# Moving the slot computation of a router one slot later in an attention and mixture-of-experts kernel

## The chip, the cores and the metric

The kernel runs on one core of a Trainium2 chip. The metric is the device time of one execution in microseconds, the median of the runs shown.

## What is computed

One transformer layer on 8 batches of 512 tokens with 256 channels, in float32: causal attention with 16 heads and rotary embedding behind a layer norm, then a mixture of 8 experts with top-2 routing and a capacity per expert and batch, both with a residual. Cut to the part that the change touches:

```python
def _get_expert_inputs(x, logits, expert_capacity):      # one batch
    top_k_logits, expert_indices = jax.lax.top_k(logits, K)
    expert_probs = jax.nn.softmax(top_k_logits, axis=-1)
    ei = jnp.swapaxes(expert_indices, 0, 1).ravel()
    one_hot = jax.nn.one_hot(ei, E, dtype=jnp.int32)
    pos = jnp.cumsum(one_hot, axis=0) * one_hot - 1       # place of a token in its expert's queue
    ...
    buf = jnp.zeros((E, expert_capacity, Cc), x.dtype)
    expert_inputs = buf.at[ei.ravel(), pos.ravel()].add(xr)

x = x + attention(layernorm(x))
x = x + experts(layernorm(x))
```

## The kernel before

The kernel has two stages, the attention stage for about 570 us and the expert stage behind it. The attention stage is a software pipeline over batches b, cut into 4 groups g of 4 heads and 8 slots u; a place in it is written (g, u), or (b, g, u). Each engine has its own program: a `body_slot(b, g, u)` that emits whatever this engine does in that slot, in the order of its `if` lines, and a `body(b)` that runs through all 32 slots. Batches 0, 1, 7 and 8 are written out; batches 2 to 6 are one loop body, in which wait counts come from a register. Engines meet through semaphores only, so an engine runs its list in order, as early as its waits let it. The parts of one batch stand in the pipeline apart from each other: in pipeline step b, the scores are those of batch b, the projections and the rotary embedding those of batch b + 1, and the routing and the token scatters those of batch b - 2, so routing runs in steps 2 to 9 and rotary work in steps up to 6.

What stands around the change:

- TensorE in each slot computes scores (`pass1`, L407 and L410), the transposed scores of an earlier group (`pass2`, L424 to L436) and, in some slots, one piece of other work in the one PSUM bank `misc`. `pass1` of slot u waits for the maximum of slot u - 2. The piece of (2, 3) is the transposition "A" (L453) of the attention output; the piece of (2, 4) is the V product "V" (L77), which waits until VectorE has divided the transposed output and so freed `misc`.
- VectorE in each slot takes the maximum over the scores (L796). In (2, 1) it also copies the next V from SBUF to SBUF (L801), adds the two halves of the rotary embedding of part 2 (the "rotary sum", L824) and, in the routing steps, runs part 1 of `slots` (the "slot chain", L742 to L751): from the positions it makes the slot numbers and `put_at`, the addresses of the scatters, in seven small operations, the second of which (L743) is the comparison with the capacity and the third (L745) the minimum. In (2, 4) it takes a reciprocal (L759) and divides the attention output (L763).
- GpSimd in (2, 1) adds the output bias to the residual (`xr`, L956). In (2, 2) it computes the cosine product of the last rotary part (L937) and splits part 2 into a high and a low half (L949 and L952), once the rotary sum of part 2 is there. It also issues the 8 indirect DMAs of a batch that scatter token rows (L966), two at each place of `SCATTER_AT`; the first of them waits for the addresses (`put_done`).
- Steps 8 (from (2, 2) on) and 9 don't run in `body`; the table `LATE_SLOTS` tells at which point of the expert stage each engine runs them.

Inside VectorE's `body_slot` the order of one slot is: maximum (L796), copy of V (L801), slot chain (L742 to L751), rotary sum (L824). Inside GpSimd's it is: cosine product (L937), split (L949, L952), residual (L956), scatters (L966).

Of the kernel before, what the change touches and what calls it, by code (L numbers as in the profile page):

```python
# [67 lines left out]
def there(b, first, last):  # L68

    return not isinstance(b, int) or first <= b <= last  # L70
# [33 lines left out]
def attention_phase(nc, d, rt, block, outer):  # L104
# [11 lines left out]
    with ctx:  # L116
# [552 lines left out]
        def _(dve):  # L669
# [57 lines left out]
            def probabilities(chain, b):  # L727
                wait(dve, ex_done, b - 1)
                pr = rt["prob"][:, bass.ts(b - 2, TT * K)].rearrange("p (t k) -> p t k", k=K)
                chain(V.tensor_scalar(dlt[:], ex[:], 1.0, None, ALU.add))  # L730
                chain(V.reciprocal(dlt[:], dlt[:]))
                chain(V.tensor_copy(pr[:, :, 0], dlt[:]))
                chain(V.tensor_tensor(pr[:, :, 1], ex[:], dlt[:], ALU.mult))

            def slots(chain, b, part):
                if part == 0:
                    wait(dve, pf_done, b - 1)
                    V.tensor_tensor(posm[:], misc[:, 0:TT * K * E].rearrange("p (t k e) -> p t k e", t=TT, k=K),
                                    onehot[:], ALU.mult).then_inc(pf_out, 1)
                    return  # L740
                dve.wait_ge(pf_out, b - 1)
                chain(V.reduce_sum(pos[:], posm[:], AXX))  # L742
                chain(V.tensor_scalar(over[:], pos[:], float(CAP - 1), float(NSLOT), ALU.is_gt, ALU.mult))  # L743

                chain(V.tensor_scalar(pos[:], pos[:], float(CAP - 1), base[:, 0:1], ALU.min, ALU.add))  # L745
                chain(V.scalar_tensor_tensor(slot_f[:], picked[:].rearrange("p k t -> p t k"), -float(EROWS),
                                             pos[:], ALU.mult, ALU.add))
                chain(V.tensor_copy(rt["slot"][:, bass.ts(b - 2, TT * K)], slot_f[:].rearrange("p t k -> p (t k)")))
                V.tensor_tensor(put_at[:].rearrange("p (t k) -> p t k", k=K), slot_f[:], over[:], ALU.add)\  # L749
                    .then_inc(put_done, 1)  # L750
                chain(V.tensor_scalar(base[:], base[:], float(CAP), None, ALU.add))  # L751

            def body_slot(chain, b, g, u):
# [55 lines left out]
                    normalise(xn, x_in, mv1, rs1, xn_done)  # L809
                if (g, u) == (2, 6) and there(b, 2, 9):  # L810
                    probabilities(chain, b)
                if (g, u) == (2, 1) and there(b, 2, 9):
                    slots(chain, b, 1)
                if (g, u) in ((1, 3), (1, 6), (2, 0), (2, 5)) and there(b, -1, 6):
                    n = ((1, 3), (1, 6), (2, 0), (2, 5)).index((g, u))
# [19 lines left out]
            def body(b):  # L835
                chain = Chain(b)
                for g, u in before_late(b):
                    body_slot(chain, b, g, u)
                    if isinstance(b, int) and (b, g, u) in FIRST_SPLIT_AT:
                        rt["split_first_hi"](dve, FIRST_SPLIT_AT.index((b, g, u)))  # L840
                return chain if not there(b, -1, 7) else chain.k
# [3 lines left out]
            chain = Chain(0)  # L845
            V.memset(wr[:], 0.0).then_inc(wr_set, 1)
            body_slot(chain, -1, 0, 0)
            body_slot(chain, -1, 0, 5)

            def split_lo(i):  # L850
# [46 lines left out]
        def _(pool):  # L897
# [19 lines left out]
                        step(G.tensor_tensor(y, y, a, ALU.mult))  # L917
                G.tensor_tensor(y, y, a, ALU.mult).then_inc(done, 1)

            SCATTER_AT = ((2, 1), (2, 3), (2, 4), (2, 6))  # L920
            NEWTON = 13

            def body_slot(b, g, u):
# [30 lines left out]
                if (g, u) == (2, 1) and there(b, 1, 8):  # L954
                    wait(pool, ld_xr, 16 * b)
                    G.tensor_tensor(xr[:], xr[:], bo_all[:].unsqueeze(1).to_broadcast([P, TT, C]), ALU.add)\  # L956
                        .then_inc(xr_done, 1)
                if (g, u) in SCATTER_AT and there(b, 2, 9):
                    for n in range(2):
                        scatter(b, 2 * SCATTER_AT.index((g, u)) + n)  # L960

            def scatter(b, n):

                if n == 0:
                    wait_apart(pool, put_done, b - 1, pool_passed)
                G.indirect_dma_start(out=rt["tok"], out_offset=bass.IndirectOffsetOnAxis(ap=put_at[:, n:n + 1], axis=0),  # L966
                                     in_=hn[:, n // K, :], in_offset=None, bounds_check=NSLOT - 1, oob_is_err=False)\
                    .then_inc(st_tok, 16)
# [56 lines left out]
def first_weights(nc, d, rt, outer):  # L1025
# [35 lines left out]
    def split_first_lo(pool, j):  # L1061
# [11 lines left out]
    "pe": {-2: ((8, 2, 3), (8, 2, 5), (8, 2, 6)), -1: ((8, 3, 1), (8, 3, 2)),  # L1073
           4: ((9, 0, 1),), 5: ((9, 0, 2),), 6: ((9, 0, 4),), 7: ((9, 0, 5),), 9: ((9, 1, 5),)},
    "act": {-2: ((8, 2, 2), (8, 2, 6), (8, 2, 7)), 4: ((9, 0, 2),), 5: ((9, 0, 3),), 6: ((9, 0, 5),), 9: ((9, 1, 4),)},
    "dve": {-2: ((8, 2, 4),), -1: ((8, 3, 2), (8, 3, 3), (8, 2, 6)), 3: ((8, 3, 7),), 7: ((9, 0, 6),), 8: ((9, 1, 1), (9, 1, 2)),
            9: ((9, 1, 6), (9, 2, 1)), 10: ((9, 2, 6),)},
    "pool": {-1: ((8, 2, 3), (8, 2, 4), (8, 2, 6)), 0: ((8, 3, 4),),
             9: ((9, 2, 1), (9, 2, 3), (9, 2, 4), (9, 2, 6))},
}  # L1080


# [549 lines left out]
```

## Time and profile before

| | us |
|---|---|
| median of 3 runs | 1324.61 (1323.38 to 1328.28) |
| the profiled execution's own time | 1323.68 |
| its span, first to last instruction | 1321.8 |
| TensorE busy | 1218.9 (92%) |
| VectorE busy | 731.9 (55%) |
| GpSimd busy | 698.6 (53%) |
| ScalarE busy | 496.5 (38%) |

The profile's views are read so: a table of waits gives for each engine which line waited for which other, in total, how often and the longest; a time line gives the instructions of one engine in order, and in brackets how long the engine stood idle before one and what ended that; a table of stretches gives the busy time of each engine and the granted clock of TensorE, 1.00 being 2.4 GHz and 0.50 being 1.2 GHz; the chain of work that ended last gives runs of instructions that followed each other. Time lines show ends that overlap with the next start by about 0.1 us, since instructions of an engine are pipelined.

### The profile page before, as it was taken

The numbers are of one execution on the slowest core, as the hardware profiler recorded it, in microseconds if no ns is written. First come the engines' busy times: TensorE is split into PE (matmuls) and PEld (weight loads), VectorE is DVE, ScalarE is ACT, GpSimd is POOL, SyncE is SP. The second block draws the span as 40 slices with busy tenths as digits, with TensorE's granted clock in tenths as the row PEclk, the third lists the DMA queues.
The fourth block names the chain that finished last, engine by engine and source line by source line (L and its number), as shares of the span: only waits on it lengthen the run. The fifth ranks groups of instructions, "written<-read, shape, count | busy, mean of one in ns | idle before, by whom it ended". The sixth has DMA issues, their size and how long they took to land.

```text
span 1321.8 us, 25801 instructions
## 1 busy us (share of the span) xinstructions
PE 1218.9 (92%) x8360; PEld 1011.7 (77%) x8360; DVE 731.9 (55%) x1512; ACT 496.5 (38%) x988; POOL 698.6 (53%) x984
## 2 busy tenths in 40 slices
PE   3699999999999999988999999999999999999960
PEld 3466666666666666668899999999999999999950
DVE  5677777777777776655434343333433333433555
ACT  2145454545454545543233332233332333322310
POOL 4234335353535261576657666566675566751675
PEclk9699999999999999988999999999999999999975
DMA  5766745454545455350223111131211222101367
GB/s 134 207 232 177 226 101 166 99 164 101 160 102 161 100 154 113 125 180 30 80 65 105 57 65 61 66 99 66 65 57 66 74 95 65 57 29 33 101 200 240
DMA packets 82333, 147.86 MB, mean 112 GB/s; under 512 B 9263, under 2 KB 59832, under 8 KB 78142
## 3 DMA queue, kind: packets, MB, share of 16 engines
q1 hardware_dynamic: 64576, 111.37, 29.4%
q0 software_dynamic: 7936, 26.60, 5.9%
q10 hardware_dynamic: 9728, 8.67, 2.1%
q8 instruction: 56, 0.92, 0.3%
q14 instruction: 37, 0.30, 0.1%
HBM read 93.05 MB, written 53.61 MB: 111 GB/s over the span
## 4 chain that ended last, share of the span: by engine, by line
PE 48%; DVE 1%; POOL 1%; issue 1%; DMA 0%; POOLq 0%; DVEq 0%
PE ps L77 47%; PE ps L1266 1%; DVE raw L1429 1%; POOL wg_hi L1546 1%; POOL wf_hi L1546 1%; DMA wg_hi<-slot_outputs,slot_all 0%; POOLq L1574 0%; DVE al L1419 0%; DVE ah L1410 0%; DVE xl L1334 0%; DVEq L1574 0%; POOLq L1546 0%; POOL wp_lo L1546 0%; DVE o_sb L1444 0%; DVE gated L1457 0%
## 5 line engine op out<-in xcount | busy, mean ns | idle before, releaser
L1493 POOL TENSOR_TENSOR al<-hid,ah 128x384 fp32r<-128x384 f32 (+1 forms) x176 | 188.0, 1068 | 233.5 <-DVE ah L1410 233.5
L1362 ACT ACTIVATE fc<-ps,b_fc 128x384 f32<-128x384 f32 (+1 forms) x192 | 115.7, 602 | 452.5 <-PE ps L77 452.5
L1457 DVE SCALAR_TENSOR_TENSOR gated<-ps,b_gate,fc 128x384 f32<-128x384 f32 (+1 forms) x192 | 123.3, 642 | 238.7 <-PE ps L77 224.3
L796 DVE TENSOR_REDUCE mx<-ps 128x2 f32<-128x256 f32 (+3 forms) x256 | 205.9, 817 | 44.8 <-PE ps L410 43.3
L410 PE MATMUL ps<-kst,qst 65*128 65x256 f32 (+2 forms) x512 | 149.1, 374 | 0.0
L579 ACT ACTIVATE probs<-ps 128x512 f32<-128x512 f32 (+1 forms) x256 | 125.3, 541 | 58.3 <-PE ps L436 56.3
L1444 DVE TENSOR_TENSOR o_sb<-ps,b_proj 128x256 f32<-128x256 f32 x80 | 33.9, 424 | 177.5 <-PE ps L77 177.5
L571 ACT ACTIVATE probs<-ps 128x256 f32<-128x256 f32 (+1 forms) x128 | 62.7, 491 | 150.9 <-PE ps L427 150.4
L937 POOL TENSOR_TENSOR rope_c<-qk_b,rope_table 128x512 f32<-128x512 f32 x32 | 42.6, 1332 | 130.1 <-ACT qk_b L607 130.0
L77 PE MATMUL ps<-xh,wg_hi 128*128 128x384 f32 (+1 forms) x384 | 103.6, 351 | 0.0
L1351 ACT ACTIVATE hid<-gated 128x384 f32<-128x384 f32 (+1 forms) x192 | 102.7, 535 | 1.4 <-DVE gated L1457 1.4
L77 PE MATMUL ps<-xh,wg_lo 128*128 128x384 f32 (+1 forms) x384 | 103.1, 350 | 0.0
L77 PE MATMUL ps<-xl,wg_hi 128*128 128x384 f32 (+1 forms) x384 | 102.6, 348 | 0.0
L436 PE MATMUL ps<-qst,kst 66*128 66x512 f32 (+1 forms) x256 | 101.7, 449 | 0.0
L447 PE MATMUL ps<-probs,v_sb 128*32 128x512 f32 (+3 forms) x1024 | 95.4, 444 | 0.2
L77 PE MATMUL ps<-wp_hi,ah 128*128 128x256 f32 (+1 forms) x640 | 89.8, 283 | 2.8 <-DVE al L1419 2.8
L77 PE MATMUL ps<-xh,wf 128*128 128x384 f32 (+1 forms) x384 | 89.1, 354 | 0.4 <-issue 0.4
L77 PE MATMUL ps<-wp_lo,ah 128*128 128x256 f32 (+1 forms) x640 | 89.4, 282 | 0.0
L77 PE MATMUL ps<-wp_hi,al 128*128 128x256 f32 (+1 forms) x640 | 89.2, 282 | 0.0
L1410 DVE CAST ah<-hid 128x384 fp32r<-128x384 f32 (+1 forms) x192 | 87.8, 457 | 1.0 <-ACT hid L1351 1.0
L966 POOL DMA_INDIRECT slot_tokens<-hn,put_at x64 | 65.9, 1030 | 40.5 <-DVE put_at L749 24.2
L77 PEld LDWEIGHTS ps<-wp_hi,ah 128*128 128x128 f32 (+1 forms) x640 | 83.3, 186 | 3.5 <-issue 3.2
(181 smaller groups left out, 2575.6 us busy)
## 6 DMA issues: line engine op xcount, KB each, us to landing
qk_parts<-hilo SPq DMA_DIRECT2D x32, 512.0 KB, 2.8
qst<-qk_parts SPq DMA_DIRECT2D x64, 256.0 KB, 4.8
kst<-qk_parts SPq DMA_DIRECT2D x64, 256.0 KB, 5.2
slot_tokens<-zeros POOLq DMA_DIRECT2D x12, 816.0 KB, 6.3
rows<-slot_tokens SPq DMA_DIRECT2D x24, 384.0 KB, 3.8
slot_outputs<-o_sb SPq DMA_DIRECT2D x72, 128.0 KB, 1.7
raw<-in_wf SPq DMA_DIRECT2D x8, 1024.0 KB, 5.3
raw<-in_wg SPq DMA_DIRECT2D x8, 1024.0 KB, 7.2
```

Source lines behind the costliest of these rows:

```text
L77: last = nc.tensor.matmul(out, w, x, start=(i == 0), stop=(i == len(terms) - 1))
L410: last = mm(bank, qst[0:MROW, g, h, bass.ts(i, P)], kst[0:MROW, g, h, 0:width], start=False, stop=True, skip_group_check=True)
L436: mm(ps[:, S2 + hh, 0:T - q0], kst[0:ROWS, g, h, bass.ts(j, P)], qst[0:ROWS, g, h, q0:T], start=False, stop=True, skip_group_check=True).t ...
L447: last = mm(pvb[32 * h:32 * h + 32, P * j:T], v_sb[:, j, GH * g + h, :], probs[:, j % 2, h, P * j:T], start=(j == 0), stop=(j == TT - 1))
L579: A(probs[:, j % 2, 2 * pr + hh, P * j:T], ps[:, S2 + hh, P * j - q0:T - q0], ACT.Exp, scale=float(DH) ** -0.5).then_inc(exp_done, 1)
L796: V.reduce_max(mx[:, g % 2, i, 2 * pr:2 * pr + 2], both[:, :, 0:P * (i + 1)], AXX)\
L966: G.indirect_dma_start(out=rt["tok"], out_offset=bass.IndirectOffsetOnAxis(ap=put_at[:, n:n + 1], axis=0), in_=hn[:, n // K, :], in_offset ...
L1351: A(hid[:, hc % 2, 0:width], gated[:, hc % 2, 0:width], ACT.Silu).then_inc(hid_done, 1)
L1362: A(fc[:, hc % 2, 0:width], ps[:, FC + hc % 2, 0:width], ACT.Identity, bias=b_fc[:, e, hc:hc + 1]).then_inc(fc_out, 1)
L1410: V.tensor_copy(ah[:, (8 * n + hc) % RING, 0:width], hid[:, hc % 2, 0:width]).then_inc(ah_done, 1)
L1457: V.scalar_tensor_tensor(gated[:, hc % 2, 0:width], ps[:, GATE + hc % 2, 0:width], b_gate[:, e, hc:hc + 1], fc[:, hc % 2, 0:width], ALU.ad ...
L1493: G.tensor_tensor(al[:, at, 0:width], hid[:, hc % 2, 0:width], ah[:, at, 0:width].bitcast(F32), ALU.subtract).then_inc(al_done, 1)
```

## The change

Part 1 of `slots` moves from (2, 1) to (2, 2) on VectorE, and the first pair of scatters from (2, 1) to (2, 2) on GpSimd. The table of late slots follows: step 8 now has its slot (2, 2) among the late ones of VectorE and GpSimd, and step 9 names (2, 2) in place of (2, 1). The whole diff:

```diff
@@ -809,7 +809,7 @@
                     normalise(xn, x_in, mv1, rs1, xn_done)
                 if (g, u) == (2, 6) and there(b, 2, 9):
                     probabilities(chain, b)
-                if (g, u) == (2, 1) and there(b, 2, 9):
+                if (g, u) == (2, 2) and there(b, 2, 9):
                     slots(chain, b, 1)
                 if (g, u) in ((1, 3), (1, 6), (2, 0), (2, 5)) and there(b, -1, 6):
                     n = ((1, 3), (1, 6), (2, 0), (2, 5)).index((g, u))
@@ -917,7 +917,7 @@
                         step(G.tensor_tensor(y, y, a, ALU.mult))
                 G.tensor_tensor(y, y, a, ALU.mult).then_inc(done, 1)
 
-            SCATTER_AT = ((2, 1), (2, 3), (2, 4), (2, 6))
+            SCATTER_AT = ((2, 2), (2, 3), (2, 4), (2, 6))
             NEWTON = 13
 
             def body_slot(b, g, u):
@@ -1073,10 +1073,10 @@
-    "dve": {-2: ((8, 2, 4),), -1: ((8, 3, 2), (8, 3, 3), (8, 2, 6)), 3: ((8, 3, 7),), 7: ((9, 0, 6),), 8: ((9, 1, 1), (9, 1, 2)),
-            9: ((9, 1, 6), (9, 2, 1)), 10: ((9, 2, 6),)},
-    "pool": {-1: ((8, 2, 3), (8, 2, 4), (8, 2, 6)), 0: ((8, 3, 4),),
-             9: ((9, 2, 1), (9, 2, 3), (9, 2, 4), (9, 2, 6))},
+    "dve": {-2: ((8, 2, 2), (8, 2, 4)), -1: ((8, 3, 2), (8, 3, 3), (8, 2, 6)), 3: ((8, 3, 7),), 7: ((9, 0, 6),), 8: ((9, 1, 1), (9, 1, 2)),
+            9: ((9, 1, 6), (9, 2, 2)), 10: ((9, 2, 6),)},
+    "pool": {-1: ((8, 2, 2), (8, 2, 3), (8, 2, 4), (8, 2, 6)), 0: ((8, 3, 4),),
+             9: ((9, 2, 2), (9, 2, 3), (9, 2, 4), (9, 2, 6))},
```

On VectorE, in the loop body of batches 2 to 6, at the seam of the slots (2, 1) and (2, 2): the copy of V, then what now stands between it and the first operation of the slot chain (the register rows compute a wait's count).

```order
 L57 REGISTER_ALU
 L801 COPY v_sb<-v_next 128x64x16
+L824 TENSOR_TENSOR rope_s<-rope_c,rope_s 128x512
+L57 REGISTER_ALU
+L796 TENSOR_REDUCE mx<-ps 128x2
 L742 TENSOR_REDUCE pos<-posm 128x8
 L676 REGISTER_ALU
```

The rotary sum and the maximum of (2, 2) have moved ahead of the slot chain, which they followed before.

On GpSimd, in the same loop body, directly behind the residual add (L956): the scatters, the cosine product and the split.

```order
 L57 REGISTER_ALU
-L966 DMA slot_tokens<-hn,put_at 9792x256 x2
-L57 REGISTER_ALU
-L937 TENSOR_TENSOR rope_c<-qk_b,rope_table 128x512
-L949 TENSOR_SCALAR hilo<-rope_s 128x512
-L952 TENSOR_TENSOR hilo<-rope_s,hilo 128x512
-L966 DMA slot_tokens<-hn,put_at 9792x256 x6
+L937 TENSOR_TENSOR rope_c<-qk_b,rope_table 128x512
+L949 TENSOR_SCALAR hilo<-rope_s 128x512
+L952 TENSOR_TENSOR hilo<-rope_s,hilo 128x512
+L57 REGISTER_ALU
+L966 DMA slot_tokens<-hn,put_at 9792x256 x8
```

The first two scatters, with their wait for the addresses, have moved behind the cosine product and the split, so all eight now stand in one row.

## Rows read from the trace of the kernel before

**Rows 1.** The page, part 1: busy us, share of the span and instructions.

```profile
PE 1218.9 (92%) x8360; PEld 1011.7 (77%) x8360; DVE 731.9 (55%) x1512; ACT 496.5 (38%) x988; POOL 698.6 (53%) x984
```

**Rows 2.** Table of waits, TensorE: us in total, times, longest us.

```profile
PE ps L407 <- DVE mx L796: 5.7, 7, 1.0
...
PE ps L77 <- DVE attn L763: 1.0, 6, 0.2
```

**Rows 3.** Time line of VectorE in batch 3: start us, us, engine, line, operation.

```profile
263.61 2.54 DVE L801 COPY v_sb<-v_next 128x1024 f32<-128x1024 f32 x1
266.07 0.21 DVE L742 TENSOR_REDUCE pos<-posm 128x8 f32<-128x64 f32 x1
266.31 0.17 DVE L743 TENSOR_SCALAR over<-pos 128x8 f32<-128x8 f32 x1
...
267.56 0.69 DVE L824 TENSOR_TENSOR rope_s<-rope_c,rope_s 128x512 f32<-128x512 f32 x1
...
269.65 0.42 DVE L763 TENSOR_TENSOR attn<-ps,rden 128x256 f32<-128x256 f32 x1
```

**Rows 4.** Time line of TensorE in batch 3.

```profile
268.91 0.29 PE L407 MATMUL ps<-causal_bf,ident_bf 128*128 128x128 bf16 x2 [0.96 <-DVE mx L796]
...
270.13 0.50 PE L77 MATMUL ps<-wv_hi,xnT_hi 128*128 128x256 f32 x2 [0.17 <-DVE attn L763]
```

**Rows 5.** Time line of GpSimd in batch 3.

```profile
262.77 2.83 POOL L956 TENSOR_TENSOR xr<-xr,bo_all 128x1024 f32<-128x1024 f32 x1
268.37 1.07 POOL L966 DMA_INDIRECT slot_tokens<-hn,put_at  x1 [2.78 <-DVE put_at L749]
...
270.75 1.30 POOL L937 TENSOR_TENSOR rope_c<-qk_b,rope_table 128x512 f32<-128x512 f32 x1
```

**Rows 6.** Time line of VectorE in batch 7.

```profile
525.01 0.69 DVE L801 COPY v_sb<-v_next 128x1024 f32<-128x1024 f32 x1 [0.75 <-PE ps L447]
...
528.67 0.26 DVE L759 RECIPROCAL rden<-ps 128x16 f32<-128x16 f32 x1 [0.38 <-PE ps L453]
```

**Rows 7.** Time line of VectorE in batch 1.

```profile
130.12 2.55 DVE L801 COPY v_sb<-v_next 128x1024 f32<-128x1024 f32 x1
132.60 1.77 DVE L824 TENSOR_TENSOR rope_s<-rope_c,rope_s 128x512 f32<-128x512 f32 x1
134.29 1.27 DVE L796 TENSOR_REDUCE mx<-ps 128x2 f32<-128x512 f32 x2
...
135.76 0.42 DVE L763 TENSOR_TENSOR attn<-ps,rden 128x256 f32<-128x256 f32 x1
```

**Rows 8.** Time line of GpSimd in batch 1.

```profile
132.09 1.73 POOL L937 TENSOR_TENSOR rope_c<-qk_b,rope_table 128x512 f32<-128x512 f32 x1
134.45 0.62 POOL L949 TENSOR_SCALAR hilo<-rope_s 128x512 fp32r<-128x512 f32 x1 [0.64 <-DVE rope_s L824]
135.16 1.28 POOL L952 TENSOR_TENSOR hilo<-rope_s,hilo 128x512 fp32r<-128x512 f32 x1
```

**Rows 9.** Time line of VectorE in batch 8.

```profile
569.95 1.57 DVE L743 TENSOR_SCALAR over<-pos 128x8 f32<-128x8 f32 x1
```

**Rows 10.** Time line of GpSimd in batch 8.

```profile
566.94 4.55 POOL L1063 TENSOR_TENSOR wp_lo<-raw,wp_hi 128x2048 fp32r<-128x2048 f32 x1 [3.58 <-DVE wp_hi L1059]
```

**Rows 11.** Time line of TensorE, two longer waits.

```profile
67.83 0.60 PE L467 MATMUL ps<-consts_sb,mx 128*4 128x128 f32 x4 [1.59 <-DVE mx L796]
...
642.76 0.81 PE L77 MATMUL ps<-xh,wf_hi 128*128 128x456 f32 x2 [2.06 <-DVE xl L1334]
```

**Rows 12.** Table of stretches: length, busy us (instructions) per engine, PEclk, DMA share, GB/s.

```profile
70.20:73.40 3.20, 3.20 (x13) 2.09 (x12) 2.95 (x5) 1.13 (x3) 1.12 (x2) 0.54 0.44 169
264.00:290.00 26.00, 24.73 (x181) 16.24 (x180) 19.74 (x44) 11.55 (x23) 16.11 (x18) 1.00 0.62 188
...
643.70:646.80 3.10, 3.10 (x10) 2.69 (x9) 0.00 (x0) 1.05 (x2) 0.22 (x1) 0.54 0.02 5
```

**Rows 13.** The chain that ended last: start us, us, what.

```profile
642.76 17.74 PE ps L77 x108
...
695.99 21.13 PE ps L77 x144
```

## The prediction, made before the change was run

> **What bounds the kernel now.** I read the page first: TensorE is busy 92% of the span [rows 1], and in the attention batch read below its granted clock is full [rows 12]. So time is won or lost here only where TensorE stands still, or runs at the lower clock. The table of waits tells where it stands still for VectorE: 5.7 us in 7 waits for a maximum and 1.0 us in 6 waits for the divided attention output, both at lines of the change's neighbourhood [rows 2]. Then I read the time lines of one loop batch (batch 3; batches 2 to 6 run the same loop body) around slot (2, 2). VectorE has no idle bracket from the copy of V at 263.61 to the division that ends at 269.65 + 0.42 = 270.07 us: it is late, and TensorE waits for it [rows 3]. TensorE waits 0.96 us for the maximum of (2, 2), does the scores of slot (2, 4), waits 0.17 us for the division and starts the V product at 270.13, 0.06 us behind the division's end [rows 4]. GpSimd finishes the residual add at 262.77 + 2.83 = 265.60 and then idles 2.78 us for the addresses; the cosine product comes behind two scatters, at 270.75 [rows 5]. VectorE is late because its copy took 2.54 us here. In batch 7, where GpSimd runs nothing beside it, it took 0.69 us [rows 3, 6].
>
> **The change part by part.** On VectorE seven small operations of slots() move behind the rotary sum of (2, 1) and the maximum of (2, 2). From the sum over pos at 266.07 to the next start at 267.56 they take 1.49 us [rows 3]. Nothing is added, so by VectorE's order alone the division, behind both blocks, ends when it did; only the maximum of (2, 2) comes earlier. TensorE would then lose its wait of 0.96 us at slot (2, 4) and find the same 0.96 us in front of the V product. The swap alone is worth nothing.
>
> What is not neutral is GpSimd's order. The first pair of scatters, and with it the wait for the addresses, goes behind the cosine product and the two halves of the split of part 2 at (2, 2). These three large operations now start where GpSimd used to idle, beside VectorE's late block. Batch 1 has no routing, and its GpSimd order (residual add, cosine product, two halves) is already that of the change, so it shows what they do. The cosine product starts at 132.09, right behind the residual add. VectorE's waiting copy goes first, but the rotary sum behind it then takes 1.77 us in place of 0.69 and ends at 134.37, 0.55 us after the cosine product (132.09 + 1.73 = 133.82) [rows 3, 7, 8]. It was held until the cosine product let go. The split follows, its second half at 135.16 [rows 8].
>
> - *Held rotary sum.* In batch 1 the division ends 135.76 + 0.42 = 136.18, which is 6.06 us after the start of the copy [rows 7]. With the slot chain put in it is 6.06 + 1.49 = 7.55. In batch 3 before it is 270.07 - 263.61 = 6.46. So the division, and the V product with it, comes 1.09 us later.
> - *Held slot chain.* The pair of maxima in batch 1 starts at 134.29 and takes 1.27 [rows 7], so the chain starts at about 134.9 on that clock and its second operation at 135.15, just when the second half of the split (135.16 to 136.44) begins. Whether operations of eight columns are held too is shown in batch 8: the comparison of slots(), 0.17 us in batch 3, took 1.57 us under GpSimd's weight split and ended at 571.52, next to that split's end at 571.49 [rows 3, 9, 10]. So one of the chain's operations waits for 136.44: 1.0 us if the comparison slips in first, 1.2 us if not. Bounds 0 and 1.28 (a whole half). I take 1.1, which is what the overlap of the rows gives.
> - Sum per batch: 1.09 + 1.1 = 2.2 us, in the five batches 2 to 6: **11.0 us**. TensorE's waits here go from 1.13 to about 3.3 us a batch, at least 2.4 of it in one piece before the V product.
> - *The clock.* A longer wait can cost more than its length. Two waits of TensorE of 1.59 and 2.06 us, at 66.2 and 640.7, were each followed by a stretch at the lower level (0.54 over 70.2 to 73.4 and over 643.7 to 646.8, edges included: 1.2 GHz), while the wait of 0.96 us in batch 3 was not (1.00 over 264 to 290) [rows 11, 12]. The wait that I forecast is longer than all three. Price of one such stretch: the 108 matmuls from 642.76 took 17.74 us, 144 of the same line at full clock 21.13, so 108 would be 15.85: 1.9 us [rows 13]. Bounds 0 and 1.9 a batch. I take 1.2, since the stretch may begin while TensorE still waits and need not come in each batch: 5 x 1.2 = **6 us**.
> - The Trainium skill ("TensorE: Matmul & The Clock Gate", Rules for kernel authors) warns of a throughput drop only for idle gaps longer than the one forecast here. By it the clock would hold, and the sum would be 11 us and not 17.
> - *Batches 7, 8, 9.* Batch 7 has no rotary work; its division waited 0.38 us for TensorE, not the other way [rows 6], and the chain keeps its length: 0. In batches 8 and 9 the moved pieces keep their neighbours but for a branch: 0.
> - *Scatters and stores.* In the loop the first scatters start some 3 us later and run without a gap, so all eight end about as before. The cosine product and the split's store on SP come earlier; their next readers (the last rotary sum at (2, 7), the next batch's stacks) showed no wait worth a row. Put at 0. What waits on GpSimd behind the addresses is now only scatters, so its idle 2.78 us a batch [rows 5] goes and buys nothing.
>
> Sum: 11 + 6 = 17 us. The profiled execution took 1323.68 us, 0.9 under the median of 1324.61; against the median the sum gives 1341.6, against the profiled run 1340.7. I say **1341 us**.
>
> **The rivals.**
> - *Stall without the clock* (11 us, 1335.6): the wait goes in two pieces, or the gate lets it pass. For it: six waits of 0.96 or less passed. Against: the two falls above.
> - *Half the stall* (5.5 us, 1330, or 1333 to 1336 with some falls): only the rotary sum is held and the chain slips between GpSimd's operations, since the split's second half may itself have to wait. Against it: the held comparison of batch 8.
> - *Not slower.* The point that decides is which goes first on VectorE's and GpSimd's common ground, the cosine product or the rotary sum. If the cosine product started only behind the sum (its input late, or GpSimd slow to pass its wait in the loop, where the count comes from a register), sum and chain would run as before and the swap alone would be left: 1324.6. If the earlier maximum also bought TensorE its 1.13 us a batch, 5.6 us would be gained: 1319. For it: the maximum is what TensorE waits for longest. Against: the V product waits for the division, which can't come earlier behind a VectorE without idle time, and in batch 1 the cosine product did start first.
> - *More than forecast*: two of the chain's operations held and a fall in each batch, 5 x (2.5 + 1.9) = 22 us, 1347.
>
> **How the numbers follow.** About 0.5% (6.6 us) is what a measurement of this kernel can tell from no change: under 1318 is faster, over 1331.2 slower. Chances: forecast (1337 to 1345) 0.58; stall without the clock (1332 to 1337) 0.20; half the stall 0.09, of which half is under 1331; not slower 0.08, of which 0.01 is under 1318; more 0.05. Slower therefore 0.88, same 0.11, faster 0.01. The range reaches from the half stall at 1331 to the upper case at 1347 and leaves about 0.15 outside.
>
> **What would show it.** Right: in batches 2 to 6 the rotary sum behind the copy takes about 1.77 us and not 0.69; one of the comparison and the minimum of slots() takes 1.1 to 1.4 us; the division ends about 8.6 us after the start of the copy; TensorE's wait for the maximum shrinks to near 0.5 and its wait for the division grows from 0.17 to 2.5 us or more; the granted clock drops behind it. Batch 7 and everything from the transition on keep their length. Wrong: a rotary sum of 0.69 us, or a V product that starts where it did. If the wait grows by 2.2 us and the time by only 11, the clock term was mine alone.

## The result and the profile after

The change makes the kernel slower: a median of 1345.69 us (1341.37 to 1349.06, 6 runs) against 1324.89 (1321.84 to 1328.28, 6 runs), a ratio of 1.0161 with a 95% interval of 1.0140 to 1.0182. The profiled execution spans 1343.0 us, 21.2 more than before. One run of the fifth experiment below (1692.2 us) and one of the kernel before beside it (1387.51 us) were slow at a lower mean granted clock, 0.65 and 0.83 where the others have 0.96; the medians given there count them, the ratio leaves them out.

The page, part 1, answers to [rows 1], and its row of the granted clock (tenths, in 40 slices of the span) shows a new pattern:

```profile
PE 1226.3 (91%) x8360; PEld 1016.2 (76%) x8360; DVE 743.3 (55%) x1512; ACT 496.5 (37%) x988; POOL 698.4 (52%) x984
...
PEclk9689999989898989989899999999999999999985
```

TensorE runs the same 8360 matmuls, and an 8 stands in the clock's row about every second slice of the loop: once in each of the batches 3 to 6. The table of waits of TensorE answers to [rows 2]:

```profile
PE ps L77 <- DVE attn L763: 14.1, 6, 2.8
...
PE ps L407 <- DVE mx L796: 3.9, 8, 0.6
```

The wait for the maximum shrank, as the change's order suggests. The wait for the division, 0.2 us at most before, is now 2.8 us. VectorE's time line of batch 3 answers to [rows 3]:

```profile
268.59 2.54 DVE L801 COPY v_sb<-v_next 128x1024 f32<-128x1024 f32 x1
271.05 1.77 DVE L824 TENSOR_TENSOR rope_s<-rope_c,rope_s 128x512 f32<-128x512 f32 x1
...
273.57 0.17 DVE L743 TENSOR_SCALAR over<-pos 128x8 f32<-128x8 f32 x1
273.78 1.26 DVE L745 TENSOR_SCALAR pos<-pos,base 128x8 f32<-128x8 f32 x1
...
276.83 0.42 DVE L763 TENSOR_TENSOR attn<-ps,rden 128x256 f32<-128x256 f32 x1
```

The rotary sum takes 1.77 us in place of 0.69 and the minimum 1.26 in place of 0.23; the division ends 276.83 + 0.42 - 268.59 = 8.66 us after the copy's start, 6.46 before. GpSimd's time line of the same batch answers to [rows 5] and shows what runs beside the two:

```profile
270.53 1.74 POOL L937 TENSOR_TENSOR rope_c<-qk_b,rope_table 128x512 f32<-128x512 f32 x1
...
273.74 1.27 POOL L952 TENSOR_TENSOR hilo<-rope_s,hilo 128x512 fp32r<-128x512 f32 x1
276.65 1.06 POOL L966 DMA_INDIRECT slot_tokens<-hn,put_at  x1 [1.65 <-DVE put_at L749]
```

The cosine product ends at 272.27 and the rotary sum 0.55 us later; the split's second half ends at 275.01 and the minimum at 275.04. TensorE's time line answers to [rows 4]:

```profile
273.47 0.29 PE L407 MATMUL ps<-causal_bf,ident_bf 128*128 128x128 bf16 x2 [0.55 <-DVE mx L796]
...
277.31 0.79 PE L77 MATMUL ps<-wv_hi,xnT_hi 128*128 128x256 f32 x2 [2.78 <-DVE attn L763]
```

Its two waits are 3.33 us together, 1.13 before. The first pair of the V product takes 0.79 us and not 0.50, and the table of stretches (length, then busy us of the five rows of engines, granted clock, DMA share, GB/s) tells why:

```profile
200.00:212.00 12.00, 8.65 (x55) 5.14 (x55) 9.79 (x19) 2.07 (x4) 8.20 (x8) 0.86 0.35 129
...
276.50:283.10 6.60, 5.79 (x28) 4.09 (x28) 4.08 (x9) 0.60 (x1) 4.97 (x5) 0.52 0.36 133
283.30:340.40 57.10, 56.53 (x436) 36.86 (x435) 43.02 (x95) 29.89 (x61) 18.96 (x41) 1.00 0.48 122
```

From 276.50, 0.8 us before the wait ends, TensorE has its lower level, 1.2 GHz, for 6.6 us, and works in 5.79 of them. In batch 2 the stretch is about half as long: a mean of 0.86 over the 12 us around that batch's V product is what 3.4 us at half the clock make.

### The profile page after: what moved, and what is told of

The parts are those of the page before. It is cut to its first block, busy times and chain, and to the rows that moved or that the text cites. A ratio compares the mean times of both kernels' runs of the same rounds, so it can differ in the third digit from the quotient of the medians.

```text
span 1343.0 us, 25801 instructions
## 1 busy us (share of the span) xinstructions
PE 1226.3 (91%) x8360; PEld 1016.2 (76%) x8360; DVE 743.3 (55%) x1512; ACT 496.5 (37%) x988; POOL 698.4 (52%) x984
## 4 chain that ended last, share of the span: by engine, by line
PE 47%; POOL 1%; DVE 1%; issue 1%; DMA 0%; POOLq 0%; DVEq 0%
PE ps L77 46%; PE ps L1266 1%; DVE raw L1429 1%; POOL wf_hi L1546 1%; POOL wg_hi L1546 1%; DMA wg_hi<-slot_outputs,slot_all 0%; POOLq L1574 0%; POOL wp_lo L1546 0%; DVE al L1419 0%; DVE ah L1410 0%; DVE xl L1334 0%; DVEq L1574 0%; POOLq L1546 0%; DVE o_sb L1444 0%; DVE gated L1457 0%
## 5 line engine op out<-in xcount | busy, mean ns | idle before, releaser
L410 PEld LDWEIGHTS ps<-kst,qst 65*128 65x128 f32 x512 | 82.2, 202 | 2.4
```

Source lines behind the costliest of these rows:

```text
L410: last = mm(bank, qst[0:MROW, g, h, bass.ts(i, P)], kst[0:MROW, g, h, 0:width], start=False, stop=True, skip_group_check=True)
```

## The experiments

The theory: GpSimd's cosine product and split, moved ahead of the scatters' wait, hold VectorE's rotary sum and slot chain; TensorE's two waits, together, grow by 2.2 us a batch, and its clock falls at the longer one, before the V product. The rivals: VectorE's own order is the cause; only one of the two holds counts; the second half of the loss sits elsewhere than in the clock.

**VectorE's half alone.** Against the change:

```diff
-            SCATTER_AT = ((2, 2), (2, 3), (2, 4), (2, 6))
+            SCATTER_AT = ((2, 1), (2, 3), (2, 4), (2, 6))
```

with the late slots of GpSimd as before.

> VectorE's half of the change alone: the slot chain stands behind the rotary sum and the maximum of (2, 2), GpSimd keeps the order of before (residual add, first two scatters, cosine product, split). Theory (the loss comes from what GpSimd runs beside VectorE's late block, not from VectorE's order): in batches 2 to 6 the rotary sum takes 0.69 us again and the slot chain 1.5 us, the division ends about 6.5 us after the start of the copy of V, TensorE's wait for the maximum is gone and about 1.1 us stand before the V product; 1325 us, the clock full in the loop. GpSimd's split comes about 1.2 us later than before and can hold the sine product of (2, 5) for up to 1.2 us, so up to 0.5 us a batch may be lost behind it: 1325 to 1328. Rival (VectorE's order is the cause: the late chain delays the division or the scatters): most of the 21 us, 1338 to 1346.

Measured: 1329.27 us (9 runs) against 1324.22 of before in the same session, ratio 1.0043 (1.0027 to 1.0059). The large loss is gone, but some 5 us stay, a little over the range I gave. Rows of VectorE, GpSimd and TensorE in batch 4, from their time lines:

```profile
340.21 0.42 DVE L763 TENSOR_TENSOR attn<-ps,rden 128x256 f32<-128x256 f32 x1
...
344.66 1.55 DVE L819 TENSOR_TENSOR rope_s<-rope_s,rope_table 128x512 f32<-128x512 f32 x1
...
344.38 1.28 POOL L952 TENSOR_TENSOR hilo<-rope_s,hilo 128x512 fp32r<-128x512 f32 x1
...
340.69 0.50 PE L77 MATMUL ps<-wv_hi,xnT_hi 128*128 128x256 f32 x2 [1.39 <-DVE attn L763]
349.73 0.60 PE L467 MATMUL ps<-consts_sb,mx 128*4 128x128 f32 x4 [0.93 <-DVE mx L796]
```

The division ends 6.55 us after the copy's start at 334.08, as before to 0.1 us: the order alone leaves it in place. But the addresses are ready later, so the split comes later and now holds the sine product of (2, 5), 1.55 us in place of 0.69, and 0.93 us of it reach TensorE as a new wait at (3, 0). Batches 2, 5 and 6 have this wait too (0.93 to 1.09 us); in batch 3 it is missing, but there the clock falls behind the V product (0.59 over 272.7 to 276.1). The residue is thus a third hold in four of the five batches; the last experiment tests that.

**GpSimd's half alone.** Against the change, the slot chain goes back to (2, 1), with VectorE's late slots as before:

```diff
-                if (g, u) == (2, 2) and there(b, 2, 9):
+                if (g, u) == (2, 1) and there(b, 2, 9):
                     slots(chain, b, 1)
```

> GpSimd's half of the change alone: the first two scatters behind the cosine product and the split, VectorE in the order of before (copy of V, slot chain, rotary sum, maximum). Theory: the cosine product starts right behind the residual add and now holds an operation of the slot chain for about 1.05 us; the rotary sum comes when GpSimd has run dry and takes 0.69 us; the split runs beside operations that read PSUM and holds nothing. The division ends about 7.5 us after the start of the copy, TensorE waits 2.2 us a batch in place of 1.13: 5.4 us for five batches without the clock, 1330; with falls of the clock behind that wait up to 1343. Rival (it takes VectorE's order too): 1325 us.

Measured: 1329.47 us (10 runs), ratio 1.0038 (1.0018 to 1.0057). Batch 3, VectorE, GpSimd and TensorE:

```profile
268.50 1.00 DVE L743 TENSOR_SCALAR over<-pos 128x8 f32<-128x8 f32 x1
...
270.58 0.69 DVE L824 TENSOR_TENSOR rope_s<-rope_c,rope_s 128x512 f32<-128x512 f32 x1
...
272.67 0.42 DVE L763 TENSOR_TENSOR attn<-ps,rden 128x256 f32<-128x256 f32 x1
...
267.75 1.73 POOL L937 TENSOR_TENSOR rope_c<-qk_b,rope_table 128x512 f32<-128x512 f32 x1
272.20 1.27 POOL L952 TENSOR_TENSOR hilo<-rope_s,hilo 128x512 fp32r<-128x512 f32 x1
...
271.93 0.28 PE L407 MATMUL ps<-causal_bf,ident_bf 128*128 128x128 bf16 x2 [1.80 <-DVE mx L796]
```

Now the comparison is held until the cosine product ends (269.48 and 269.50), and the rotary sum is free. The split's second half runs beside the division, which reads PSUM and takes its usual 0.42 us. The division ends 7.29 us after the copy's start at 265.80, 0.83 later than before and 0.2 earlier than expected. So either half alone costs some 5 us and both together 21: only the two new orders together put both the rotary sum and the chain beside GpSimd's large operations.

**The split one slot later.** Against the change:

```diff
-                if (g, u) in ((1, 5), (2, 0), (2, 2), (2, 7)) and not first and there(b, 0, 6):
-                    n = ((1, 5), (2, 0), (2, 2), (2, 7)).index((g, u))
+                if (g, u) in ((1, 5), (2, 0), (2, 3), (2, 7)) and not first and there(b, 0, 6):
+                    n = ((1, 5), (2, 0), (2, 3), (2, 7)).index((g, u))
```

> The change with one more move on GpSimd: the split of rotary part 2 goes from (2, 2) to (2, 3), behind the first two scatters. Theory: the rotary sum is still held by the cosine product (1.77 us), the slot chain is not held (1.5 us), the division ends about 7.55 us after the start of the copy (8.7 in the change), TensorE's wait for the division is about 1.7 us (2.8 in the change). That takes 5.5 us off the sum of stalls; whether the clock still falls behind a wait of 1.7 us is open: 1330 if it never falls, up to 1341 if it falls in each batch. Rival (the held chain costs nothing, the rotary sum is all): no gain over the change, 1345.

Measured: 1338.88 us (4 runs), ratio 1.0110 (1.0073 to 1.0147), between the two ends. Batch 3 of VectorE and TensorE, then the table of stretches around the V product of batches 2 to 6:

```profile
268.49 1.77 DVE L824 TENSOR_TENSOR rope_s<-rope_c,rope_s 128x512 f32<-128x512 f32 x1
...
271.22 0.23 DVE L745 TENSOR_SCALAR pos<-pos,base 128x8 f32<-128x8 f32 x1
...
273.25 0.42 DVE L763 TENSOR_TENSOR attn<-ps,rden 128x256 f32<-128x256 f32 x1
...
273.73 0.80 PE L77 MATMUL ps<-wv_hi,xnT_hi 128*128 128x256 f32 x2 [1.76 <-DVE attn L763]
...
200.00:212.00 12.00, 9.68 (x68) 6.89 (x67) 8.95 (x23) 2.99 (x6) 7.25 (x8) 0.86 0.24 88
270.00:282.00 12.00, 9.69 (x56) 6.91 (x55) 8.09 (x19) 2.35 (x5) 7.43 (x8) 0.72 0.26 96
341.00:353.00 12.00, 9.68 (x68) 7.09 (x67) 9.05 (x23) 3.10 (x6) 7.31 (x8) 0.86 0.25 92
413.00:425.00 12.00, 10.28 (x60) 7.01 (x60) 8.14 (x17) 3.16 (x6) 8.86 (x9) 0.72 0.29 107
484.00:496.00 12.00, 9.88 (x77) 6.64 (x75) 10.04 (x21) 5.06 (x10) 8.88 (x9) 1.00 0.42 134
```

Without the split beside it the chain is free and the division ends 7.64 us after the copy's start at 266.03, against 8.66 in the change: the held chain is worth 1.0 us a batch, the held rotary sum the other 1.2. The rival by which the rotary sum is all falls. The clock still falls in four of the five batches.

**The wait filled with matmuls.** Against the change, in TensorE's body:

```diff
+                        if (g, u) == (2, 4) and not isinstance(b, int):
+                            wait(pe, exp_done, tiles2(s - 2, 5, 0) - 2)
+                            for _ in range(10):
+                                mm(ps[:, S2 + 1, :].rearrange("p (h k) -> p h k", h=4), ident_bf[:],
+                                   later_bf[:].unsqueeze(1).to_broadcast([P, 4, P]), start=True, stop=True,
+                                   skip_group_check=True)
                         if (g, u) in PIECES:
                             piece(b, g, u)
```

> The change, with ten matmuls of 512 columns put into TensorE's wait before the V product in batches 2 to 6; they write a PSUM bank that the next scores overwrite, and nothing reads them. They fill about 2.1 of the 2.8 us. Theory (the wait costs 11 us as such and the rest of the 21 us is TensorE running at the lower clock behind it): the wait and its place stay, the granted clock stays at 1.00 over the loop, 1336 us, about 10 us under the change. Rival (the other 10 us are lost elsewhere, in the scatters, the stores or the tail): 1345 or more.

Measured: 1333.74 us (6 runs), ratio 1.0072 (1.0047 to 1.0096). TensorE in batch 3, the stretch behind it, and the copies of V on VectorE in batches 2, 3, 4 and 7 (their line is L807 here):

```profile
269.73 2.33 PE L543 MATMUL ps<-later_bf,ident_bf 128*128 128x512 bf16 x10
272.68 0.51 PE L77 MATMUL ps<-wv_hi,xnT_hi 128*128 128x256 f32 x2 [0.61 <-DVE attn L769]
...
271.50:278.20 6.70, 6.09 (x48) 4.35 (x47) 5.71 (x10) 1.66 (x4) 4.96 (x5) 1.00 0.41 154
...
194.61 2.54 DVE L807 COPY v_sb<-v_next 128x1024 f32<-128x1024 f32 x1
...
263.94 2.54 DVE L807 COPY v_sb<-v_next 128x1024 f32<-128x1024 f32 x1
...
333.28 2.54 DVE L807 COPY v_sb<-v_next 128x1024 f32<-128x1024 f32 x1
...
534.18 0.69 DVE L807 COPY v_sb<-v_next 128x1024 f32<-128x1024 f32 x1 [0.75 <-PE ps L447]
```

With useless work in the wait the V product starts no earlier, yet the clock stays at 1.00, and the kernel is 0.9% faster than the change (1.0161 against 1.0072, about 12 us). The batch takes 69.34 us from copy to copy, before it took 67.12 and in the change 71.83 (next two fences). So this batch loses 2.22 us to the wait itself and 2.49 to the clock. Over the five batches, from the copy of batch 2 to that of batch 7, it is 534.18 - 194.61 = 339.57 us here, 525.01 - 196.49 = 328.52 before and 548.81 - 197.71 = 351.10 in the change: 11.05 us for the waits and 11.53 for the clock.

Before, batches 2 and 4 (batch 3 began at 263.61, batch 7 at 525.01):

```profile
196.49 2.54 DVE L801 COPY v_sb<-v_next 128x1024 f32<-128x1024 f32 x1
...
330.73 2.54 DVE L801 COPY v_sb<-v_next 128x1024 f32<-128x1024 f32 x1
```

After, batches 2, 4 and 7 (batch 3 began at 268.59):

```profile
197.71 2.54 DVE L801 COPY v_sb<-v_next 128x1024 f32<-128x1024 f32 x1
...
340.42 2.54 DVE L801 COPY v_sb<-v_next 128x1024 f32<-128x1024 f32 x1
...
548.81 0.69 DVE L801 COPY v_sb<-v_next 128x1024 f32<-128x1024 f32 x1 [0.75 <-PE ps L447]
```

**The residual add behind the rotary sum.** Against the kernel before; the order of VectorE is not touched, and GpSimd's late slots are those of the change:

```diff
-            SCATTER_AT = ((2, 1), (2, 3), (2, 4), (2, 6))
+            SCATTER_AT = ((2, 2), (2, 3), (2, 4), (2, 6))
...
+                if (g, u) == ((2, 2) if there(b, 1, 6) else (2, 1)) and there(b, 1, 8):
+                    if there(b, 1, 6):
+                        wait_apart(pool, rope_done, 4 * b + 4 + 3, pool_passed)
+                    wait(pool, ld_xr, 16 * b)
+                    G.tensor_tensor(xr[:], xr[:], bo_all[:].unsqueeze(1).to_broadcast([P, TT, C]), ALU.add)\
+                        .then_inc(xr_done, 1)
                 if (g, u - 1) in Q_AT and there(b, -1, 6):
...
-                if (g, u) == (2, 1) and there(b, 1, 8):
-                    wait(pool, ld_xr, 16 * b)
-                    G.tensor_tensor(xr[:], xr[:], bo_all[:].unsqueeze(1).to_broadcast([P, TT, C]), ALU.add)\
-                        .then_inc(xr_done, 1)
```

> The version that the theory recommends: VectorE in the order of before; on GpSimd the residual add, in batches 1 to 6, goes from (2, 1) to (2, 2) and waits there for the rotary sum, followed by the cosine product, the split and then all scatters. So GpSimd runs nothing beside VectorE's copy, slot chain and rotary sum, and its large operations run beside VectorE's operations on PSUM. Theory: the copy of V takes 0.68 us and not 2.54, the chain 1.5, the rotary sum 0.69; the division is ready before TensorE needs it and the 1.13 us of waits a batch (0.7 in batch 1) go: 1324.9 - 5 x 1.13 - 0.7 = 1318.5 us, ratio 0.995. Rival (TensorE then waits for something else here, such as the maximum or the rotary parts that come later): 1325 us; slower if the later add or the later split holds the sine product of (2, 5).

Measured: 1317.32 us (11 runs) against 1324.10, ratio 0.9950 (0.9932 to 0.9969): faster than both kernels, by the amount expected. Batch 3 of VectorE, and the add on GpSimd:

```profile
260.89 0.68 DVE L801 COPY v_sb<-v_next 128x1024 f32<-128x1024 f32 x1
...
262.97 0.69 DVE L824 TENSOR_TENSOR rope_s<-rope_c,rope_s 128x512 f32<-128x512 f32 x1
...
265.16 0.26 DVE L759 RECIPROCAL rden<-ps 128x16 f32<-128x16 f32 x1 [0.30 <-PE ps L453]
...
264.01 2.37 POOL L937 TENSOR_TENSOR xr<-xr,bo_all 128x1024 f32<-128x1024 f32 x1 [3.93 <-DVE rope_s L824]
```

The copy takes 0.68 us, and VectorE, late before, now waits 0.30 us for TensorE. The add waits 3.93 us, which nobody needs.

**The change with GpSimd's wait in front.** Against the change:

```diff
+                if (g, u) == (2, 2) and there(b, 2, 6):
+                    wait_apart(pool, put_done, b - 1, pool_passed)
                 if (g, u - 1) in Q_AT and there(b, -1, 6):
```

> The change, and GpSimd in batches 2 to 6 waits for the addresses already in front of the cosine product of (2, 2); its order is that of the change (residual add, cosine product, split, all scatters). So the cosine product and the split start only behind VectorE's rotary sum, maximum and slot chain. Theory: rotary sum 0.69 us and chain 1.5 us as in VectorE's half alone, and no sine product is held behind them, since the split ends some 2.4 us earlier than there; the 0.93 us wait for a maximum at (3, 0) and the held sine products of the first experiment are gone. 1324 to 1326 us, the same as before within a quarter of a per cent. Rival (VectorE's order costs the 4 to 5 us of the first experiment by itself): 1329 us.

Measured: 1322.60 us (12 runs) against 1324.46, ratio 0.9997 (0.9980 to 1.0014). Batch 3 of VectorE and GpSimd, then TensorE's waits:

```profile
266.58 0.68 DVE L824 TENSOR_TENSOR rope_s<-rope_c,rope_s 128x512 f32<-128x512 f32 x1
...
268.22 0.23 DVE L745 TENSOR_SCALAR pos<-pos,base 128x8 f32<-128x8 f32 x1
...
269.48 1.26 POOL L939 TENSOR_TENSOR rope_c<-qk_b,rope_table 128x512 f32<-128x512 f32 x1 [3.38 <-DVE put_at L749]
...
PE ps L77 <- DVE attn L763: 7.1, 6, 1.4
...
PE ps L467 <- DVE mx L796: 1.6, 1, 1.6
```

With both of the change's moves kept and only GpSimd made to idle, the 21 us are gone. The waits at (3, 0) are gone too (one other, of 1.6 us, is left), so in those four batches the residue of the first experiment was the held sine product. The early maximum is worth nothing: TensorE's 0.96 us before it have become part of the 1.4 us before the V product.

## Why the prediction was right

- *Range and direction.* 1341 us were forecast in 1331 to 1347, and 1345.69 were measured: slower, as forecast, with a cost term that was too small. The time lies just outside the forecast's own band of 1337 to 1345 and nearer to the rival *more than forecast* (1347, chance 0.05), which had the fall in each batch right and its two held operations wrong. That it lies inside the range is in part luck: the loop alone lost 22.6 us in the profiles, which on the median before would be 1347.5.
- *The swap alone is worth nothing.* Right, shown by the last experiment at 0.9997, to 0.2% either way. The first experiment alone would not have shown it, since it moved the split onto the sine product.
- *The held rotary sum.* 1.77 us forecast from batch 1 [rows 7], 1.77 measured in the five batches, and the cosine product did start right behind the residual add in the loop as in batch 1. The rival of the late cosine product falls.
- *The held slot chain.* 1.1 us taken, from an operation of eight columns that batch 8 showed held [rows 9, 10]. Measured 1.0 (8.66 against 7.64 us with the split moved away); the comparison slipped in first and the minimum was held, the cheaper of the two cases given.
- *The stall.* 2.2 us a batch and 11 us in all; measured, with the clock kept up, 2.22 in batch 3, 11.05 over the five batches, and a ratio of 1.0072 (9.5 us). TensorE's two waits came to 3.33 us, 3.3 forecast.
- *The clock.* This term was mis-sized: 1.2 us a batch were taken between 0 and 1.9, and 2.49 were measured in batch 3, about 11.5 us over the five batches and not 6. A fall came in each batch, and in batches 3 to 6 the lower level stayed for 6.6 us and more, while the price was read from places where it stayed for half of that [rows 12, 13]. Batch 2, whose stretch was as short as those, lost only 1.5 us to it (70.88 from copy to copy, less 67.12 and the 2.2 of the waits). The upper bound failed with it: it took one such stretch for the longest. The trace of the kernel before has a longer one, at the end of a wait of 3.13 us: granted clock 0.50 over 575.28 to 578.69 and 0.56 on to 582.10.
- *The rule on the clock.* "TensorE: Matmul & The Clock Gate" of the Trainium skill (Why this matters for your kernels) warns only of longer idle gaps; the prediction cites the rule under another heading. That shorter ones pass, as the prediction read it, the measurement decides against: the clock fell at the wait of 2.78 us in each of the five batches, and at waits of 1.76 in four of five.
- *GpSimd's idle time.* Partly wrong: it did not go, but shrank from 2.78 to 1.65 us, and bought nothing, as said. The last scatter ended about as before against the batch's start.
- *Batches 7 to 9.* From the copy of batch 7 (548.81 us) to the end the kernel takes 794.2 us, 796.8 before: no loss there. In the eight profiles of this document that stretch takes 793.7 to 798.6 us, so the 2.6 us less are within its scatter.

Why one operation holds another is told here as far as these traces show it: VectorE's operations that read two tensors in SBUF, or copy or scale from SBUF to SBUF, ended next to the end of GpSimd's operation (0.02 to 0.56 us behind it), and those that read PSUM kept their length beside it. The Trainium skill ("SBUF — State Buffer", Who interferes with whom) describes that as a port pair of the two engines that one instruction holds to its end; the rows agree, down to the 0.17 us comparison that takes 1.00.

## What to carry to other kernels

Where VectorE and GpSimd share a stretch, the order of GpSimd's work is part of VectorE's critical path: put large GpSimd operations beside VectorE's operations on PSUM, and let GpSimd idle beside its copies and two-input operations, small ones too. A wait that looks like waste can be what keeps the two apart; here taking it away cost 21 us, and putting one in (the last two experiments) won them back or gained 0.5%. When a change lengthens a wait of TensorE, price the clock behind it as well: filling the wait with useless matmuls measures that price in one run.

## What was not expected of the hardware

The clock's fall depends on more than the length of the wait, and it is not the same in each batch. Waits of 1.4 us before the V product were followed by the lower level in one batch of five, in the first experiment and again in the last (where it is the one batch that took 68.73 us in place of 67.2), waits of 1.80 for the maximum in two of five, waits of 1.76 with another 0.55 about 2.8 us earlier in four of five, and 2.78 in all five. Rows of the second experiment, batches 2 and 3, where the same wait of 1.80 us stands in both (a mean of 0.79 over 8 us holds a stretch at the lower level, 1.00 none):

```profile
202.00:210.00 8.00, 7.13 (x46) 5.59 (x47) 5.91 (x12) 1.79 (x3) 6.09 (x7) 0.79 0.31 115
271.00:279.00 8.00, 6.90 (x53) 5.03 (x54) 7.02 (x13) 2.59 (x5) 6.04 (x7) 1.00 0.31 115
```

What decides it was not tried further.
